# VectorE's bias additions of the ball block's first feed-forward product, placed ahead of the chains of small operations

## The diff under test

In VectorE's program the call of `hidden` moves from behind the chains and `keys` to a place behind `output_rows` and `update`. In a step that has both, the two bias additions now come before `step_length` (step 5), `step_factors` (step 7), `applied` and `row_norms` (step 9), and `row_variances` and `limit_rows` (step 11). The other engines' programs and all operations stay the same.

```diff
@@ vector_steps, step(G)
             for p in range(2):
                 if at(G, 19 + p) is not None:
                     update(at(G, 19 + p), p)
+            if among(G, F1):
+                for m in among(G, F1)[1]:
+                    hidden(among(G, F1)[0], m)
             if at(G, 22) is not None:
                 step_length(at(G, 22), "m2", th1_ask)
             if at(G, 23) is not None:
@@
                 limit_rows(at(G, -21))
             if tile_due(G, 7) is not None:
                 keys(tile_due(G, 7))
-            if among(G, F1):
-                for m in among(G, F1)[1]:
-                    hidden(among(G, F1)[0], m)
             if rows_due(G):
                 rows(*rows_due(G))
             if at(G, 33) is not None:
```

## What the kernel has to compute

```python
def plin(x, w, b):
    return expmap0(logmap0(x) @ w + b)

# x: rows of the batch after the attention's step (mobius_add), then
u2 = layer_norm(logmap0(x)) * (1 + scale) + shift
f  = logmap0(expmap0(u2)) @ w_f1 + b_f1      # 256 -> 1024, the product of the change
y  = logmap0(expmap0(f)) @ w_f2 + b_f2       # 1024 -> 256
x  = mobius_add(x, expmap0(gate * y))
```

## The kernel as it stood

| what | value |
|---|---|
| time, median of 3 (lowest to highest) | 3371.13 us (3369.37 to 3375.45) |
| profiled execution: time, span | 3368.89 us, 3367.1 us |
| busy shares of the span: TensorE, VectorE, ScalarE, GpSimd | 93%, 62%, 51%, 17% |
| first and last of the 64 bias additions (L1622) start | 1313.1 us, 1941.7 us |
| one bias addition, 128x512, median | 0.75 us |
| stretch 1511 to 1551 us: TensorE, VectorE, ScalarE, GpSimd busy | 33.27, 36.25, 25.30, 18.03 us of 40 |
| stretch 1480 to 1511 us: TensorE, VectorE busy | 31.00, 23.64 us of 31 |
| `step_length` in step 5 of a round of 16: first operation starts, last ends | 1508.99 us, 1509.56 us |
| TensorE's waits for a bias addition at the chunks' own matmuls (L1832), all after 1850 us | 12.8 us, 5 times |

### Its profile

One profiled execution on the slowest core, in us unless ns is written; L12 is line 12 of the kernel. 1 busy time (PEld: TensorE's weight loads), 2 busy tenths in 40 slices (PEclk: granted clock), 3 DMA queues, 4 the chain that ended last, 5 costly groups with the idle time before them and its releaser, 6 DMA issues. The chain is left out here.

```text
span 3367.1 us, 53624 instructions
## 1 busy us (share of the span) xinstructions
PE 3142.3 (93%) x18984; PEld 1774.3 (53%) x18984; DVE 2103.0 (62%) x6476; ACT 1706.6 (51%) x3219; POOL 560.1 (17%) x696
## 2 busy tenths in 40 slices
PE   7999999999996788998998758999999999999998
PEld 3455555555554433444344435566666666666665
DVE  3233343343346567778776648777777777777783
ACT  2243343433443366656555325666666666666662
POOL 0000000000002334434442221111111111111110
PEclk9999999999998799999999889999999999999999
DMA  5110111101100200000000030000000000001000
GB/s 191 58 54 29 56 38 48 67 32 42 60 10 14 87 9 9 7 17 15 12 13 13 10 146 23 17 23 23 23 23 26 23 23 29 29 29 29 24 25 29
DMA packets 77763, 120.81 MB, mean 36 GB/s; under 512 B 10083, under 2 KB 66088, under 8 KB 72376
## 3 DMA queue, kind: packets, MB, share of 16 engines
q1 hardware_dynamic: 77496, 117.37, 10.3%
HBM read 96.33 MB, written 16.83 MB: 34 GB/s over the span
## 5 line engine op out<-in xcount | busy, mean ns | idle before, releaser
L2608 PE MATMUL wps<-w_wqkv,w_hT 128*128 128x512 f32 x768 | 375.8, 613 | 3.1 <-DMA w_wo<-in_wwo 3.1
L1244 ACT ACTIVATE bb_pr<-ps 128x2048 f32<-128x2048 f32 x128 | 240.2, 1877 | 245.3 <-PE ps L1763 244.7
L2201 POOL TENSOR_TENSOR w_rn<-w_n,w_mhalf 128x16 f32<-128x16 f32 x64 | 186.4, 2913 | 1006.5 <-DVE w_n L2395 1006.5
L1179 POOL TENSOR_TENSOR b_routs<-b_rins,b_expo 128x4 f32<-128x4 f32 x88 | 89.9, 1022 | 1387.3 <-DVE b_rins L1398 1387.3
L2646 PE MATMUL wps<-w_xnT,w_w 128*128 128x512 f32 (+1 forms) x704 | 317.3, 593 | 2.6 <-DVE w_xnT L2458 1.4
L2229 ACT ACTIVATE w_pr<-w_sm,w_nmx,w_rn 128x256 f32<-128x256 f32 (+1 forms) x512 | 286.9, 566 | 1.1 <-DVE w_nmx L2376 0.3
L635 PE MATMUL ps<-xT,b_late 128*128 128x512 f32 x512 | 247.6, 606 | 4.3 <-DMA rb<-in_eb 4.3
L651 PE MATMUL ps<-hid,b_late 128*128 128x512 f32 x512 | 240.8, 592 | 0.0
L2646 PEld LDWEIGHTS wps<-w_xnT,w_w 128*128 128x128 f32 (+1 forms) x704 | 132.2, 188 | 151.6 <-issue 146.4
L2608 PEld LDWEIGHTS wps<-w_wqkv,w_hT 128*128 128x128 f32 x768 | 132.0, 191 | 121.0 <-issue 121.0
L2238 ACT ACTIVATE w_qkr<-wps 128x512 f32<-128x512 f32 x128 | 75.5, 590 | 233.7 <-PE wps L2608 233.7
(11 more groups left out here) (330 smaller groups left out, 6430.0 us busy)
## 6 DMA issues: line engine op xcount, KB each, us to landing
b_late<-in_ew SPq DMA_DIRECT2D x32, 1024.0 KB, 6.8
w_xa<-xs SPq DMA_DIRECT2D x16, 512.0 KB, 3.9
w_xin<-xs SPq DMA_DIRECT2D x64, 128.0 KB, 4.2
xT<-in_xT SPq DMA_DIRECT2D x8, 512.0 KB, 3.8
xres<-in_x SPq DMA_DIRECT2D x32, 128.0 KB, 2.2
x<-x1t SPq DMA_DIRECT2D x32, 128.0 KB, 1.7
b_mod<-ada SPq DMA_DIRECT2D x16, 256.0 KB, 3.1
xs<-bb_wb SPq DMA_DIRECT2D x8, 512.0 KB, 2.9
```

The lines of the kernel that those rows point to most:

```text
L1244: a.activation(pr[:, G % 2], ps[:, SC:SC + 4], ACT.Exp, scale=DH ** -0.5).then_inc(p_ok, 1)
L2201: g.tensor_tensor(rn[:, i % 2, t], n2[:, n % 2, 1], mhalf[:], ALU.pow).then_inc(nr_ok, 1)
L2608: ins = te.matmul(to, hT[:, i % 2, k, t * P:(t + 1) * P], wqkv[:, i // B, k, s * 512:(s + 1) * 512], start=(k == 0), stop=(k == KD - 1))
```

## On the chip

Run time went up by 0.69%.

The changed kernel takes 3393.4 us (median of 6 runs, 3392.58 to 3397.24) against 3370.64 us for the kernel before in the same runs: 22.8 us more, ratio 1.0069 with the interval 1.0056 to 1.0082. That is slower by more than 0.2%, and outside the range that was forecast. The profiled execution of the changed kernel is its longest (3397.24 us, span 3395.5 us).

The account below looks back on a forecast made before the run. TensorE bounds the whole kernel, but VectorE the steps touched. The 16.1 us of waits move at no cost; about 4 us added less perhaps 1 us makes +3 us: 3374 us, range 3358 to 3388 us.

Parts of the forecast that it names:

- The waits of 16.1 us behind the bias additions go: Attention loop: TensorE's 16.1 us of waits for bias additions move whole to VectorE's later releases for heads' transpose and `keys`.
- The moved waits cost nothing: At the heads' transpose and `keys`: VectorE's later releases come no earlier, so the moved waits add nothing.
- the sum is +3 us: Whole kernel: about 4 us added in the loop, perhaps 1 us given back after it; no change by 0.2%.
- The strongest way to slower: Behind `keys`: slow spells of TensorE, two groups of eight matmuls in seven rounds, about 12 us, 3386 us; slower 0.30.
- The busy stretch of VectorE is pushed back: Step 5: operations of about 0.6 us now follow the bias additions; seven rounds make about 4 us.
- Behind the loop the change gives back about 1 us: After the loop: the last batch's first additions no longer stand behind two root requests, giving back perhaps 1 us.

## Looking back

### Why the prediction was wrong

The main cause of the 22.8 us is that the change gathered TensorE's short waits for VectorE into two long ones a round (a round is the 16 steps of one batch's attention), in a middle round of 4.25 and 3.58 us, and that TensorE's clock was at about half behind each of them, a slow spell, in steps where TensorE and VectorE hand work to each other without slack. This is so in four rounds, 0 to 3, and they took 14.4 us longer (403.4 against 389.0 us). With TensorE's waits there filled by repeated products, which can release nothing earlier, the same four rounds took 392.3 us, 11.1 us less; the last three batches, whose bias additions were put back in that kernel, don't lie in these rounds. Against a kernel with the same three batches put back and no fills, the whole time fell by 8.5 us (3387.03 to 3378.51 us). Over the rounds of batches 0 to 4 the granted clock was 0.97 of full speed before the change, 0.95 after it and 1.00 with the fills. The second cause lies in the last batches: with their bias additions alone put back the changed kernel took 6.4 us less. How much of that is a late chain of operations and how much again the clock stays open. Point by point:

1. *The waits of 16.1 us behind the bias additions go, but move whole to releases that VectorE gives later in the same queue.* Right in kind. The waits of 9.4 us ahead of the projections and of 6.7 us ahead of the turned keys are gone, and those for the heads' transpose (`take`) and for VectorE's emptying of the turned keys (`keys`) grew by 13.3 and 13.7 us. They grew by more than went, 27.0 against 16.1 us. VectorE doesn't only do the same work in another order: with the bias additions ahead it waits for TensorE's chunks, 36.9 us over the block against 14.6 us before.

2. *The moved waits cost nothing, so that the sum is +3 us.* This is the step that failed: the sum put the cost of the moved waits at nothing, and in four rounds the slow clock behind them cost 11.1 us. The forecast took the length of the waits for their whole cost. Behind the gathered wait of 4.25 us the granted clock was 0.54, and eight matmuls took 1.91 instead of 1.06 us and the next eight 1.93 instead of 1.14 us. Behind the one of 3.58 us it was 0.51, and a chunk took 3.78 instead of 1.98 us. The first spell makes the chunks late that VectorE's queue then waits for: the eighth chunk starts 76.6 us into a middle round, against 75.0 us with the waits filled and 74.3 us before the change. The section "HAM oscillation — how this bites in real kernels" of the Trainium skill's page "TensorE: Matmul & The Clock Gate" tells of a matmul loop that waits for a DMA at every tile: the clock falls back at each wait, and the price is paid again for every tile. The trace agrees in kind, with one slow spell behind each gathered wait of the four rounds, though TensorE waits for VectorE here and not for a DMA.

3. *The strongest way to slower: the gathered waits put slow spells where TensorE is the bound, about 12 us, 3386 us.* This was the mechanism that happened, but it stood as a rival with a chance of 0.30 and not in the sum. That its 12 us lie near the 11.1 us is luck: two errors cancel. It counted 1.7 us a round, for two groups of matmuls behind `keys`, where the two spells, one of them behind `take`, cost about 1.6 and 2.6 us a round, of which some 1.4 us came back in step 15. And it counted seven rounds, where both spells stand in four.

4. *The busy stretch of VectorE is pushed back by 0.6 us a round.* Right in size, but not in seven rounds: step 8 takes 0.6 us more in rounds 1 to 4 (7.0 instead of 6.4 us in the middle rounds) and no more in round 0 and in the last one. With the waits filled a middle round takes 99.8 us against 98.6 to 99.1 us before, so about 1 us of a round is left for VectorE's order and for what the fills themselves cost. With the bias additions of steps 5 and 7 alone moved ahead, and those of steps 9 and 11 left behind the chains, the kernel took 3373.16 us, ratio 1.0004 (0.9995 to 1.0014). There too TensorE waited 4.25 us and ran slowly behind it, but the eighth chunk still started 74.8 us into the round, as what came next waited for VectorE anyway.

5. *Behind the loop the change gives back about 1 us.* Not seen: the part behind the last exponential took 130.6 us against 129.7 us, and 130.6 us too with the last three batches' bias additions put back. But the round just ahead of it held the second thing that the sum lacked; its intervals took 81.1 instead of 73.4 us. In this last round with attention VectorE keeps up with TensorE. It waits for the fifth and sixth chunk in step 9 before it may apply the step and sum the rows, and does that 5.4 us later within the round, about 2.4 us of it at these two additions. The angles come late, the logarithm that needs them stands ahead of an exponential in ScalarE's queue, and TensorE waits 3.06 us for that exponential. Two slow spells that the kernel before doesn't have lie in this round as well: in one the two chunks took 4.79 instead of 3.70 us, the other stands behind the wait of 3.06 us and one of 1.25 us and made three groups of matmuls 2.9 us longer. With batches 5 to 7 put back behind the chains the kernel took 3387.03 us instead of 3393.4 us; the chain and the clock were not told apart there.

With the waits of batches 0 to 4 filled and batches 5 to 7 back, the kernel took 3378.51 us, 8.3 us above the kernel before. In the profiles some 3.3 us of this lie in rounds 0 to 3 (VectorE's order and the fills, not told apart), and 3.4 us in round 4, which takes 94.9 us without the fills and 98.0 us with them, so that there the filling costs more than it gives back. What is left was not taken apart. Filling the second of the two waits alone gave nothing (3394.84 us): the time won in step 12 was lost in the same round, in two of the four rounds to a wait of 2.5 us and a slow spell three steps later, in the other two to that wait and a longer first spell. The kernel before has slow spells of its own, one or two in a round; whether it would gain by filled waits was not tried, so the 11.1 us say what the slow clock costs the changed kernel, and not what the kernel before would take without it.

### What to carry to other kernels

Where two engines hand banks to each other, moving a release ahead can just move the wait to the next release of the same queue, as it did here; before counting it as neutral, look at what the longer wait does to TensorE's clock and whether the matmuls behind it are waited for. Work that waits for another engine should not be put ahead of a chain that is ready: in an in-order queue the chain then waits too, and everything that hangs on it. If waits have to stay, several short ones can be cheaper than one long one, and repeated matmuls into a bank that isn't given out yet are a quick test of how much of a loss is the clock, if they fill all the gathered waits of the loop and not one alone.

### What the hardware showed

More work made the kernel faster: a projection five times, a chunk three times and four transposes five times, in each of five rounds, took 8.5 us off the time (3387.03 to 3378.51 us). What was not expected is how short a wait could have a slow spell behind it. In round 0 of the kernel with two filled waits 2.27 us were left ahead of the heads' products, and the scores behind them took 2.09 instead of 1.14 us (timeline of TensorE):

```profile
1333.40 1.31 PE L1776 MATMUL ps<-bb_pr,b_late 128*32 128x512 f32 x8 [2.27 <-DVE bb_turned L1477]
1334.64 2.09 PE L1763 MATMUL ps<-b_late 32*128 32x512 f32 x8
```

In round 2 of the same kernel 1.67 us were left there, and the products took 1.07 us and the scores 1.14 us. The length of the wait alone doesn't tell, though. In that round a wait of 2.47 us for the output rows had sixteen matmuls of 5.31 us behind it; in the kernel with the second wait alone filled, the same wait in the same round had them at full speed:

```profile
1577.76 0.66 PE L1797 MATMUL ps<-b_ident,b_late 128*128 128x128 f32 x4 [2.47 <-DVE bb_ya L1638]
1578.25 3.62 PE L1849 MATMUL ps<-bb_wf,bb_fT 128*128 128x256 f32 x16
```
